# Attention rows in a two-layer transformer kernel: three stored parts repeated by the loads, x1 written over x, row buffers as a ring of pairs

## The diff under test

Each kind is stored once, as its three parts; the repetition into six groups of 8 rows is made by three loads, where it was made by three stores. The ring's layout puts a pair's 256 rows side by side, so the fixed operand of each matmul has a stride of 8 elements instead of 4. The loads of a kind have one semaphore for each place of the ring. The slots of stores and loads move by a few, and the next sequence's first three gate loads move from slots 52, 54, 57 to 55, 57, 61. x1 is written over x_all, and layer 1's normalised rows, with the token number beside them, have a tile xk of their own.

```diff
-PAIR = 2 * P
+RTL = 2
+RTX = RTL * P
+BY_HEAD, BY_TOKEN = "p (q x s) -> p q x s", "p (q s x) -> p q x s"
...
-        x_all = sb("x_all", [P, TILES, D + 1])
-        x1_all = sb("x1_all", [P, TILES, D])
+        x_all = sb("x_all", [P, TILES, D])
...
+        xk = sb("xk", [P, TILES, D + 1])
...
-        qk_dram = nc.dram_tensor("qk_scratch", (2, 4, NROW // HD, P, S), BF16).ap()
+        qk_dram = nc.dram_tensor("qk_scratch", (2, 4, 3, P, S), BF16).ap()
...
+        def ring(m, r0, r1, n):
+            return m[r0:r1, n % RING, :].rearrange("p (j x) -> p j x", j=NJ)
...
             def store_rows(K, kind):
-                side = kind % 2
                 sp.wait_ge(split_step, 14 * K + (4, 11, 7, 14)[kind])
-                of = (parts, parts2)[kind // 2][:, side]
-                for at, a, b in (((0, 0, 3), (3, 0, 2), (5, 0, 1)), ((0, 0, 3), (3, 1, 3), (5, 2, 3)))[side]:
-                    sp.dma_start(qk_dram[K % 2, kind, at:at + b - a].rearrange("n p s -> p n s"),
-                                 of[:, a:b, :]).then_inc(rows_stored[kind], 16)
-            def spread ... top_queries ... top_keys ... bottom_queries ... bottom_keys
+                sp.dma_start(qk_dram[K % 2, kind].rearrange("n p s -> p n s"),
+                             (parts, parts2)[kind // 2][:, kind % 2, :, :]).then_inc(rows_stored[kind], 16)
+
+            def load_rows(n, kind):
+                K, x0 = n * RTL // TPB, RTX * (n % (TPB // RTL))
+                if n >= RING:
+                    sp.wait_ge(ex_psum, NU * RTL * (n - RING + 1))
+                sp.wait_ge(rows_stored[kind], 16 * (K + 1))
+                m, base = (QT, KT)[kind % 2], HALF * (kind // 2)
+                for at, a, b in (((0, 0, 3), (3, 0, 2), (5, 0, 1)), ((0, 0, 3), (3, 1, 3), (5, 2, 3)))[kind % 2]:
+                    r0 = base + HD * at
+                    sp.dma_start(ring(m, r0, r0 + HD * (b - a), n),
+                                 qk_dram[K % 2, kind, a:b].rearrange("n (d j) s -> (n d) j s", d=HD)[:, :, x0:x0 + RTX])\
+                        .then_inc(rows_loaded[kind][n % RING], 16)
...
                 if 0 <= k + 1 < B:
-                    l == 29: store 0; 34: store 2; 37: load 0 and 2; 40: store 1; 43: load 1; 45: store 3; 49: load 3
-                    l == 59: load 0, 1, 2, 3 of the second pair
+                    for kind, stored, loaded in ((0, 29, 33), (2, 35, 38), (1, 41, 43), (3, 46, 49)):
+                        if l == stored:
+                            store_rows(k + 1, kind)
+                        if l == loaded:
+                            load_rows(TPB // RTL * (k + 1), kind)
+                    if RTL < TPB and l == 59:
+                        for kind in range(4):
+                            load_rows(TPB // RTL * (k + 1) + 1, kind)
...
             def reorder(K, side, part):
...
+                to_form, of_form = ((BY_HEAD, BY_TOKEN), (BY_TOKEN, BY_HEAD))[side]
+                pool.tensor_copy(parts2[:, side, part, :].rearrange(to_form, q=TPB // RTL, s=BLK),
+                                 parts[:, side, part, :].rearrange(of_form, q=TPB // RTL, s=BLK)).then_inc(split_step, 1)
...
-            def head(m, r0, r1, t, h):
-                return woven(m, r0, r1, t // 2 % RING, t % 2).rearrange("p j (s h) -> p (j s) h", h=NH)[:, :, h]
+            def fixed(m, r0, r1, t, h, c):
+                x = NH * (t % RTL) + h
+                return m[r0:r1, t // RTL % RING, :].rearrange("p (js x) -> p js x", x=NH * RTL)[:, P * c:P * c + P, x]
+
+            def moving(m, r0, r1, t, h):
+                x0 = P * (t % RTL) + BLK * h
+                return ring(m, r0, r1, t // RTL)[:, :, x0:x0 + BLK]
...
-                if nxt and l in (52, 54, 57):
-                    gates_in(k + 1, (52, 54, 57).index(l))
+                if nxt and l in (55, 57, 61):
+                    gates_in(k + 1, (55, 57, 61).index(l))
...
-                    dve.tensor_tensor(x1_all[:, rows, :], MS[:, :].rearrange("p (c d) -> p c d", d=D),
-                                      x_all[:, rows, 0:D], ALU.add).then_inc(ms_emptied, 1)
+                    dve.tensor_tensor(x_all[:, rows, :], MS[:, :].rearrange("p (c d) -> p c d", d=D),
+                                      x_all[:, rows, :], ALU.add).then_inc(ms_emptied, 1)
```

More of the change, by code:

```diff
@@ L133, in build @@
         parts2 = sb("parts2", [P, 2, 3, S], BF16)
-        QT = sb("QT", [P, RING, NJ * PAIR], BF16)
-        KT = sb("KT", [P, RING, NJ * PAIR], BF16)
+        QT = sb("QT", [P, RING, NJ * RTX], BF16)
+        KT = sb("KT", [P, RING, NJ * RTX], BF16)
         vb = sb("vb", [P, TPB, P])
@@ L294, in build @@
         valsT_ready = sem("valsT_ready")
-        top_loaded = [sem(f"top_loaded{n}") for n in range(2 * RING)]
-        keys_loaded = [sem(f"keys_loaded{n}") for n in range(RING)]
+        rows_loaded = [[sem(f"rows_loaded{kind}{r}") for r in range(RING)] for kind in range(4)]
         rows_stored = [sem(f"rows_stored{n}") for n in range(4)]
-        bottom_loaded = [sem(f"bottom_loaded{n}") for n in range(RING)]
         gate_loaded = [sem(f"gate_loaded{n}") for n in range(3)]
@@ L460, in _ @@
             xv = d["x"].rearrange("(t p) d -> p t d", p=P)
-            sp.dma_start(x_all[:, 0:TPB, 0:D], xv[:, 0:TPB, :]).then_inc(s_x0, 16)
+            sp.dma_start(x_all[:, 0:TPB, :], xv[:, 0:TPB, :]).then_inc(s_x0, 16)
             for to, of in W0_LOADS:
@@ L464, in _ @@
             for a, b in ((4, 12), (12, 22), (22, 32)):
-                sp.dma_start(x_all[:, a:b, 0:D], xv[:, a:b, :]).then_inc(s_x, 16)
+                sp.dma_start(x_all[:, a:b, :], xv[:, a:b, :]).then_inc(s_x, 16)
             sp.wait_ge(rows_set, 1)
@@ L476, in store_rows @@
             def store_rows(K, kind):
-                side = kind % 2
                 sp.wait_ge(split_step, 14 * K + (4, 11, 7, 14)[kind])
-                of = (parts, parts2)[kind // 2][:, side]
-                for at, a, b in (((0, 0, 3), (3, 0, 2), (5, 0, 1)), ((0, 0, 3), (3, 1, 3), (5, 2, 3)))[side]:
-                    sp.dma_start(qk_dram[K % 2, kind, at:at + b - a].rearrange("n p s -> p n s"),
-                                 of[:, a:b, :]).then_inc(rows_stored[kind], 16)
-            def spread(K, kind):
-                sp.wait_ge(rows_stored[kind], 3 * 16 * (K + 1))
-                return qk_dram[K % 2, kind].rearrange("n (d j) s -> (n d) j s", d=HD)
@@ L522, in _ @@
                     for h in range(NH):
-                        x0 = P * (t % 2) + BLK * h
-                        sp.dma_start(plain(QT, NMROW, AROW, t // 2 % RING)[:, :, x0:x0 + BLK],
+                        x0 = P * (t % RTL) + BLK * h
+                        sp.dma_start(ring(QT, NMROW, AROW, t // RTL)[:, :, x0:x0 + BLK],
                                      nmT[12 * h:12 * h + 12, :]).then_inc(nm_rows, 16)
                 if 0 <= k + 1 < B:
[L527 to L546, removed]
+                    for kind, stored, loaded in ((0, 29, 33), (2, 35, 38), (1, 41, 43), (3, 46, 49)):
[6 more added lines that the diff above has]
+                            load_rows(TPB // RTL * (k + 1) + 1, kind)
                 if 0 <= k < B:
@@ L658, in normalize @@
                     pool.wait_ge(stats_done, 2)
-                pool.tensor_tensor(xn[:, :, :], x_all[:, rows, 0:D],
+                pool.tensor_tensor(xn[:, :, :], x_all[:, rows, :],
                                    mean[:, rows][:, :, None].to_broadcast([P, TPB, D]), ALU.subtract).then_inc(xn_ready, 1)
@@ L702, in split @@
                     if K:
-                        pool.wait_ge(rows_stored[side], 3 * 16 * K)
+                        pool.wait_ge(rows_stored[side], 16 * K)
                     pool.tensor_copy(h, f[:, :]).then_inc(split_step, 1)
@@ L717, in reorder @@
                 if K and part == 0:
[L718 to L722, removed]
+                    pool.wait_ge(rows_stored[2 + side], 16 * K)
+                to_form, of_form = ((BY_HEAD, BY_TOKEN), (BY_TOKEN, BY_HEAD))[side]
+                pool.tensor_copy(parts2[:, side, part, :].rearrange(to_form, q=TPB // RTL, s=BLK),
+                                 parts[:, side, part, :].rearrange(of_form, q=TPB // RTL, s=BLK)).then_inc(split_step, 1)
             def split_max(t):
@@ L827, in _ @@
                       allow_small_or_imprecise_dtypes=True).then_inc(poolB, 1)
-            pool.iota(x_all[:, :, D:D + 1], [[P, TILES], [1, 1]], base=0, channel_multiplier=1,
+            pool.iota(xk[:, :, D:D + 1], [[P, TILES], [1, 1]], base=0, channel_multiplier=1,
                       allow_small_or_imprecise_dtypes=True).then_inc(poolB, 1)
@@ L835, in rows_of @@
             def rows_of(b):
-                return x_all[:, bass.ds(TPB * b, TPB), 0:D]
+                return xk[:, bass.ds(TPB * b, TPB), 0:D]
             with pool.Fori(0, B // 2) as b2:
@@ L898, in _ @@
             for t in range(TILES):
-                pool.indirect_dma_start(out=xs_dram[:, :], in_=x_all[:, t, :], in_offset=None,
```

(42 more changed lines are left out.)

## What the kernel has to compute

```python
# x: (8, 512, 128); layer 0: attention (16 heads of 8) and a top-2 mixture of 16 experts
q, k, v = split((xn @ Wqkv.T + bqkv).reshape(B, 16, S, 24), 3, axis=-1)   # reshape, not transpose
scores  = einsum('bhsd,bhtd->bhst', q, k) / sqrt(8)
s = reshape(softmax(scores) @ v, (B, S, D)) @ Wo.T + bo
g = silu(xn + routed(xn, top 2 of 16) + shared(xn))
x = x + s * g                                      # this is x1 in the kernel
xn = layernorm(x)
# layer 1: convolution, scan over the tokens, gates; top-1 switch of 8 experts
x = x + L1_attn(xn) * silu(L1_ffn(xn))
```

## The kernel as it stood

| | before |
|---|---|
| time, median of 3 (us) | 1109.96 (1105.51 to 1121.73) |
| profiled execution, its own time / span (us) | 1110.22 / 1108.4 |
| PE busy | 817.0 us, 74% |
| DVE / ACT / POOL busy | 60% / 49% / 50% |
| mean granted TensorE clock | 0.876 |
| DMA queue q1 | 187298 packets, 96.45 MB, 40.8% |

### One profiled run, no edit

How to read it: one execution, slowest core, us unless ns; L and a number is a source line. 1 busy time by engine, 2 the same in 40 slices (tenths; PEclk the granted TensorE clock), 3 DMA queues, 4 the chain that set the end, 5 groups by cost and what they waited for, 6 DMA issues and landing times.

```text
span 1108.4 us, 18410 instructions
## 1 busy us (share of the span) xinstructions
PE 817.0 (74%) x6570; PEld 399.5 (36%) x6570; DVE 669.8 (60%) x1245; ACT 538.8 (49%) x1043; POOL 549.1 (50%) x661
## 2 busy tenths in 40 slices
PE   1288698698796996987986986574487556888891
PEld 1032132132232322321321321462255344777681
DVE  5656466466565664664674771558989835343337
ACT  1216455465463563654653666343365453666452
POOL 2749257356375573583592522286346762212222
PEclk9999699699898797896996999586789967999996
DMA  6697937838838659469269300100000387787332
GB/s 191 158 196 170 164 83 197 128 106 199 122 133 187 85 152 192 79 171 172 79 169 166 88 30 1 10 1 1 1 0 0 87 228 199 204 253 209 106 93 76
DMA packets 198893, 135.45 MB, mean 122 GB/s; under 512 B 73353, under 2 KB 185890, under 8 KB 198690
## 3 DMA queue, kind: packets, MB, share of 16 engines
q1 hardware_dynamic: 187298, 96.45, 40.8%
q10 hardware_dynamic: 9472, 33.82, 10.6%
q0 software_dynamic: 2048, 4.21, 1.0%
HBM read 97.79 MB, written 36.27 MB: 121 GB/s over the span
## 4 chain that ended last, share of the span: by engine, by line
PE 42%; DVE 18%; issue 14%; POOL 13%; DMA 9%; ACT 4%; SPq 1%; DVEq 0%; ACTq 0%; POOLq 0%
PE AV L981 9%; PE MX L943 8%; DMA Tt<-k_scratch 4%; PE FF L971 4%; DVE nmax L1628 3%; POOL xg L751 3%; DMA gate_scratch<-gT 3%; POOL xs_scratch L899 3%; PE MX L1230 2%; DVE U L1852 2%; PE MX L1129 1%; POOL parts L721 1%; PE MX L1292 1%; PE MB L990 1%; PE MA L1222 1%
## 5 line engine op out<-in xcount | busy, mean ns | idle before, releaser
L1628 DVE TENSOR_REDUCE nmax<-MX 128x1 f32<-128x512 f32 x512 | 334.6, 683 | 231.1 <-PE MX L943 229.5
L1344 ACT ACTIVATE E<-EX 128x512 f32<-128x512 f32 x512 | 289.4, 598 | 260.0 <-PE EX L956 243.2
L956 PE MATMUL EX<-QT,KT 51*128 51x512 bf16 x512 | 190.7, 421 | 62.5 <-issue 46.1
L943 PE MATMUL MX<-KT,QT 48*128 48x512 bf16 x512 | 193.5, 423 | 51.2 <-DVE nmax L1628 27.7
L751 POOL TENSOR_TENSOR xg<-xg,xnT 128x512 f32<-128x512 f32 x128 | 162.2, 1276 | 13.3 <-DMA xg<-gate_scratch 13.3
L981 PE MATMUL AV<-E,vp 128*32 128x512 f32 x1024 | 148.8, 655 | 1.0 <-ACT E L1344 1.0
L971 PE MATMUL FF<-xg,w_r 64*128 64x512 f32 x256 | 134.0, 603 | 7.5 <-POOL xg L751 6.7
L972 PE MATMUL MA<-xg,w_r 64*128 64x512 f32 x256 | 134.5, 605 | 0.0
L943 PEld LDWEIGHTS MX<-KT,QT 48*128 48x128 bf16 x512 | 48.4, 114 | 218.7 <-DVE nmax L1628 144.9
L782 POOL TENSOR_TENSOR vals<-OT,rden 128x128 f32<-128x128 f32 x32 | 13.1, 409 | 212.3 <-DVE rden L1636 212.3
L915 POOL DMA_INDIRECT moe_scratch<-route_buf,row_to x32 | 31.2, 974 | 111.9 <-DVE route_buf L1922 104.6
(11 more groups left out here) (287 smaller groups left out, 1468.1 us busy)
## 6 DMA issues: line engine op xcount, KB each, us to landing
xg<-gate_scratch ACTq DMA_DIRECT2D x64, 512.0 KB, 4.5
Tt<-k_scratch SPq DMA_DIRECT2D x16, 1024.0 KB, 8.7
qk_scratch<-parts SPq DMA_DIRECT2D x32, 384.0 KB, 4.8
qk_scratch<-parts SPq DMA_DIRECT2D x32, 256.0 KB, 4.8
eab<-ea_scratch SPq DMA_DIRECT2D x16, 512.0 KB
QT<-qk_scratch SPq DMA_DIRECT2D x32, 192.0 KB, 5.4
QT<-qk_scratch SPq DMA_DIRECT2D x16, 384.0 KB, 7.7
KT<-qk_scratch SPq DMA_DIRECT2D x16, 384.0 KB, 6.7
```

The source lines that it names most:

```text
L943: pe.matmul(MX[n % 2][:, :], head(QT, 0, NROW, t, h)[:, P * c:P * c + P], plain(KT, 0, NROW, t // 2 % RING)[:, :, x0:x0 + BLK], start=True ...
L956: pe.matmul(EX[n % 2][:, :], head(KT, HALF, AROW, t, h)[:, P * c:P * c + P], plain(QT, HALF, AROW, t // 2 % RING)[:, :, x0:x0 + BLK], star ...
L1344: act.activation(E[:, a % 2, h, :], EX[n % 2][:, :], ACT.Exp, scale=float(HD) ** -0.5).then_inc(e_ready, 1)
L1628: dve.tensor_reduce(nmax[t % 2][:, :, :].rearrange("p h c -> p (h c)")[:, u:u + 1], MX[G % 2][:, :], AX.X, ALU.max, negate=True).then_inc( ...
```

## A guess before measuring

TensorE was taken to bound the attention part. Waits for maxima (46 us), half clock behind them (34) and ScalarE's gate-store wait (13) made 93 us; two thirds, about 60, gave 1050 us, between 1027 and 1085.

## On the chip

The edit cost 3.4% of the run time.

The kernel became slower where a gain of 60 us was forecast: 1151.74 us (median of 4 runs, 1149.39 to 1153.09) against 1114.66 us for the kernel before on the same chip (1105.51 to 1121.73); the ratio is 1.034, with a 95% interval of 1.025 to 1.042.

A forecast was written before the change was run, and what follows sets the result against it.

The forecast's parts named there:

- less stands ahead of the maxima: SyncE's queue at each sequence's end: bottom key loads have 512-byte pieces instead of 256, leaving less before the row maxima.
- land within a microsecond or two of their need: Last tile's row maxima, each sequence: should reach QT within 1 or 2 us of the exponent matmul's need.
- the 2 us that were forecast: Landing of the last kind's store: half the stored bytes and one store of three bring it 2 to 3 us sooner.
- The loss it picked: TensorE at sequence ends: waits for the last tile's maxima, 46 us, and matmuls at clock 0.50 behind them, up to 34.
- the eight waits counted: TensorE's waits for the last tile's row maxima before the exponent matmul: 8, claimed to cost 46.1 us together.
- Moving the gate loads three slots later: Gate loads go behind the maxima and past ScalarE's wait, which costs TensorE an estimated 13 us over seven sequences.
- The total named for the other side: Time if the 1024 weight loads doubled and were exposed: 117 us added, 1165 us with the gain; slower by over 2%: 0.04.
- Twelve loads a pair cost some issue time off the path: SyncE's loads: twelve a pair instead of six cost some issue time, off the path; no size given.
- The way named for the other side: TensorE's 1024 weight loads, 114 ns each, slowed by stride 16 bytes: doubled and exposed, 117 us; slower by over 2%: 0.04.

## Looking back

### Why the prediction was wrong

Forecast was 1050 us, a gain of 60; measured was 1151.74, a loss of 37.

**The main cause of the loss is the cut of the loads.** The kernel before loaded each kind's 48 rows by one load or two; the change loads them in pieces of 24, 16 and 8 rows. With the same bytes in three loads of 16 rows the kernel took 1126.3 us instead of 1151.7, 1.004 of the kernel before instead of 1.034. In a kernel with GpSimd's old copies put back the same edit took the ratio from 1.030 (1147.5 us) to 0.997 (1118.7 us). So the cut is shown to be worth 3.0 to 3.3 per cent.

Why it costs that is inferred: the pieces are spread unevenly over the DMA engines. Even loads add 768 packets of four bytes, 12 for each of 64 sets of three loads, which matches 16 + 16 + 16 engines in use against 12 + 16 + 8. If the engines used are always the first ones, the fullest carry 24/12 + 16/16 + 8/8 = 4 rows of a set instead of 3; that is worked out and not seen, as the trace does not tell the engines apart. The Trainium skill, "DMA: Bandwidth & Descriptors", section "Why a DMA increments its semaphore by 16 and not by 1", states that a DMA issued from SyncE uses the largest number of engines up to 16 that divides the slowest dimension of both access patterns, on the lowest-numbered engines. The packet counts of these runs agree with the first half: 12, 16 and 8 make the 36 a set that they give. The row maxima stand behind such loads in SyncE's queue. The matmul that needs them came 8.2 us after their last issue, where it had been 5.9 us (medians of seven sequence ends), and 3.2 us with even loads.

**The failed step is "less stands ahead of the maxima", so that they "land within a microsecond or two of their need".** The forecast took the order in SyncE's queue (store of the last kind, its landing, the bottom key loads, the maxima) for what made them late. One part did shorten: from the last kind's first store to its loads' issue it took 4.4 us instead of 6.5, the 2 us that were forecast. That is not because half the bytes land faster (a store of three parts took 4.9 us, before 4.8), but because one store is issued where it was three. It gained nothing. More stood ahead of the maxima, not less: the bottom keys came in three uneven loads (in the fourth sequence 2.10 us to issue, before 1.23), and from the maxima's last issue to the matmul it took 8.2 us, before 5.9. And GpSimd's slower copies made the maxima themselves late: once ready they were held in the queue for 1.2 us instead of 4.1, and with the fast copies put back for 4.0 again. So the one wait a sequence made 46.9 us in seven, before 45.4, and eight other waits brought TensorE's waits for maxima to 58.8 us. Each kind's load now also stands close behind its own store, so SyncE's queue stopped for a landing for 111.2 us in all instead of 80.1.

**What the prediction had right.** The loss it picked, one wait a sequence for the maxima with the clock at 0.50 behind it, is there and is the one that the change acts on. Its price was somewhat high: the eight waits counted are seven of 45.4 us and one of 0.7 us, and the clock stood at 0.50 already 2.7 us before the gap shown, so not all the slow stretch is that gap's doing. Moving the gate loads three slots later did what it was counted for, as far as the waits tell: TensorE's wait for ScalarE in front of the exponent matmuls fell from 14.6 us to 4.3, where 13 us had been estimated. But they did not come "behind the maxima": in the fourth sequence two of them, of 512 KB each, were issued 0.9 and 2.4 us after the maxima's first transfer, and before the issue of its last was over. Whether they slow the maxima's landing was not tried; with even loads they stand at the same place, and the landing there took 2.7 us in three sequence ends and 6.6 and 7.6 us in two others. The total named for the other side, 1165 us, should be 1167 (1050 + 117).

**"Twelve loads a pair cost some issue time off the path."** True of their number: with twelve even loads the time is that of before. The twelve uneven ones of the second pair took 13.75 us to issue (370.90 to 384.65) where the six had taken 8.7 (354.81 to 363.54), and those in loads of 16 rows 8.2.

**The way named for the other side: the weight loads at a stride of 16 bytes.** They slowed, from 114 to 146 ns, not to double, and hid almost wholly behind the matmuls: with the old stride put back alone the kernel took 1146.2 us. The time went the way of that rival, and for another cause.

**What the prediction did not see: GpSimd's copies.** The new order of rows gives their inner stride 16 bytes instead of 8, and the mean copy went from 1.01 to 1.89 us, 38.7 us more in 48 copies. They stand on the path of the last kind's store, and still the old stride alone brought only 4 us (1147.5 us). Taking GpSimd's delay away turned it into a longer wait for the maxima: 18.5 us of waits for the experts' inputs fell to 2.6, and those for the maxima rose from 58.8 to 85.5. With even loads the same happened (28.0 to 3.6 us, and 23.5 to 56.9), and the fast copies were worth another 0.7%, 1118.7 us against 1126.3, which is hardly clear of the noise.

**What stays open.** With even loads and fast copies the kernel is at 0.997 of before, so the forecast gain of 60 us is not there even without the two costs: TensorE still waited 49.3 us at the seven sequence ends, 6.0 us (median) after the maxima's last issue, as before. The landings close behind each store are one possible reason, since the kernel with the repetition put back into the stores, one load a kind and the new slots still took 1140.3 us (1.015), but the old slots were not tried alone. Part of a gain may be there and be lost again: with even loads the five middle sequences took 384.9 us in the profiled execution, before 392.2 and after 406.5, but the second sequence's gap ended 11.7 us later than before, and the tail took 109.7 us instead of 100.0. The tail is not explained. It is 8.7 to 9.7 us longer in the kernel after and in both kernels with even loads, whose granted clock is 0.50 from 690 us to the end of layer 0; in the kernel after it is 0.59 over the last 45 us, where before it was 0.90 over 37 us.

### What to carry to other kernels

When a transfer is cut in pieces, count the rows of each piece, and not only bytes and descriptors: three loads of 16 rows and loads of 24, 16 and 8 rows differed by 25 us of 1150 here. Before a gain is taken from a smaller transfer, ask when what queues behind it is ready, and what else will stand ahead: here the part of the queue ahead of the maxima became 2 us shorter, and the maxima were ready later and took longer to land. And when taking one delay away changes nothing, look whether another wait grew in its place. One gap of a trace is a sample: with even loads the landing of the maxima took from 2.7 to 7.6 us.

### What the runs showed of the hardware

- GpSimd copies of 128x512 bf16 depend on the inner stride. With 8 bytes all 48 took 1.01 us in the mean, with 16 bytes 1.89; the key side's three in one sequence, whose writes have the stride, went from 3.64 to 7.10 us (timelines at 336.15 and 354.14 us), and a pair of the query side's, whose reads have it, from 1.28 to 2.25 us (325.77 and 342.78). The Trainium skill, "GPSIMD Engine Reference", section "7. Performance pitfalls for Q7 kernels", names a step between reads of over 8 bytes as costing half as much again for each element. For the reads the sense agrees, and the size here is 1.8 times; how far that section, on kernels written for these cores, holds for such a copy is not shown.
- A small VectorE operation beside GpSimd's copies took as long as they did. At the start of the kernel after (start us, us, engine line op):

```profile
41.50 6.97 POOL L688 COPY parts<-parts 128x512 bf16<-128x512 bf16 x3
41.51 7.20 DVE L1578 TENSOR_SCALAR nt<-nt 128x28 f32<-128x28 f32 x1
```

  28 elements a partition took 7.20 us, and ended with the copies; before, 2.97 us beside copies of 3.66. Another operation of this kind and size, with no copy beside it, took 0.18 us (at 53.73). In the chain of work at the start this is most of what moved the first expert product's input from 60.42 to 66.18 us.
- A TensorE weight load of 128 bf16 columns took 114 ns at a stride of 8 bytes and 146 at 16.
